# Gated slot attention: first half transposed into column tiles, second half in row tiles

### What does this kernel compute?

```python
def _gsa(q, k, v, s, g):
    def step1(hk, t):
        q_t, k_t, s_t, g_t = t
        hk = hk * jnp.exp(g_t)[:, :, None, :] + k_t[..., :, None] * s_t[..., None, :]
        ok = jnp.einsum('bhk,bhkm->bhm', q_t, hk)
        return (hk, ok)
    _, ok = jax.lax.scan(step1, hk0, (q, k, s, g))
    qv = jax.nn.softmax(ok, axis=-1)
    def step2(hv, t):
        qv_t, s_t, v_t, g_t = t
        hv = hv * jnp.exp(g_t)[..., :, None] + s_t[..., :, None] * v_t[..., None, :]
        ov = jnp.einsum('bhm,bhmv->bhv', qv_t, hv)
        return (hv, ov)
    _, ov = jax.lax.scan(step2, hv0, (qv, s, v, g))
    return ov
...
log_f = jax.nn.log_sigmoid(f).reshape(b, n, H, M)
s = 1.0 - jnp.exp(log_f)
ov = _gsa(tm(q), tm(k), tm(v), tm(s), tm(log_f))
out = tm(ov).reshape(b, n, d) * jax.nn.sigmoid(gate)
```

### What was edited?

In the first half, the slots are now scaled before the transposes (Z, in the buffer X), for first and second halves at once: a row of a second half holds only the decay, that of a first half the slots times the decay. Z is the stationary operand, in two column tiles of 64, and only the 64 masked columns of second halves move; the output has slots on its partitions and tokens along, and is summed in accT, which is turned back at the end on top of the own term, in PSUM. The own term is a product of att and the slots on GpSimd. ScalarE's transposed copy of Z serves both halves of the stage. In the second half the zero-padded pairs become two row tiles of 64 rows with 64 columns moved, the queries of a level are one product on VectorE, and ScalarE copies the results of levels 0 and 1.

```diff
+TOKEN_BANKS, TURNED_BANKS = (6, 7), (4, 5)
+POOL_MASKS = 2
+def out_bank(l, b):
+    return b if l == LEVELS - 1 else l % 2
...
-        AM = a1.take(2 * B * HG * S).rearrange("p (s g t) -> p s g t", s=2, g=B * HG)
+        AM = a1.take(B * HG * S).rearrange("p (s g t) -> p s g t", s=2, g=B * HG)
         X = a1.take(2 * B * SLOTS).rearrange("p (s n) -> p s n", s=2)
-        Y = a1.take(2 * B * SLOTS).rearrange("p (s n) -> p s n", s=2)
-        acc = a1.take(B * SLOTS)
+        YT = a1.take(B * SLOTS).rearrange("p (s q t) -> p s q t", s=2, q=8)
+        own = a1.take(B * SLOTS)
+        accT = a1.take(B * SLOTS).rearrange("p (q t) -> p q t", q=8)
+        qk = a1.take(B * S)
...
         Bt = Fl[:, 0:2].rearrange("p l b n -> p (l b n)").rearrange("p (g t) -> p g t", t=S)
-        qpair = Fl[:, 2:4].rearrange("p l b n -> p (l b n)").rearrange("p (s q j t) -> p s q j t", s=2, q=8, j=2)
-
-        sT = X.rearrange("p s n -> p (s n)")[:, 0:1024].rearrange("p (g t) -> p g t", g=8)
-        qvT = X.rearrange("p s n -> p (s n)")[:, 1024:2048].rearrange("p (g t) -> p g t", g=8)
+        QC = Fl[:, 2].rearrange("p b n -> p (b n)").rearrange("p (s q t) -> p s q t", s=2, q=8)
+        qvT = X.rearrange("p s n -> p (s n)")[:, 0:1024].rearrange("p (g t) -> p g t", g=8)
...
-        def masked_products(engine, i):
-
-            l = ORDER[i]
+        def masked_columns(engine, l):
             reached(engine, "at_second")
-            engine.wait_ge(st("am_clear"), 1)
-            if i >= 2:
...
+            if l >= 3:
+                engine.wait_ge(st("out_ready"), l - 1)
+            engine.tensor_tensor(AM[:, l % 2].rearrange("p g (k w) -> p g k w", w=S >> (l + 1)), halves_of(AT, l, 1),
+                                 pick_of(l), ALU.mult).then_inc(mark(f"am_{l}") if l <= POOL_MASKS else st("am_dve"), 1)
+        def queries_of(engine, l):
             if l >= 2:
                 engine.wait_ge(st("b_psum"), l - 1)
-            r, w = slice(64 * j, 64 * j + 64), S >> (l + 1)
-            engine.tensor_tensor(qpair[r, l % 2, :, j, :].rearrange("p q (k w) -> p q k w", w=w),
-                                 halves_of(FT[r, :, l, :], l, 1), halves_of(qvT[r], l, 1), ALU.mult)\
-                .then_inc(st(f"qpair_{j}"), 1)
-
+            engine.tensor_tensor(QC[:, l % 2].rearrange("p q (k w) -> p q k w", w=S >> (l + 1)),
+                                 halves_of(FT[:, :, l, :], l, 1), halves_of(qvT, l, 1), ALU.mult)\
+                .then_inc(st("qc_ready"), 1)
...
-            pool.memset(AM.rearrange("p s g t -> p (s g t)")[:, 2 * B * S:], 0.0).then_inc(st("am_clear"), 1)
-            for i in POOL_TURNS:
...
+            pool.wait_ge(st("qk_ready"), 2)
+            pool.tensor_tensor(qk[:, :], qT[:, :], kT[:, :], ALU.mult).then_inc(mark("qk_prod"), 1)
+            pool.memset(accT[:, :, 0:64], 0.0).then_inc(mark("acc_clear"), 1)
+            for l in range(1, POOL_MASKS + 1):
+                masked_columns(pool, l)
+            reached(pool, "sg_s")
+            pool.tensor_tensor(own.rearrange("p (g m) -> p g m", m=M), sg_s.rearrange("p (g m) -> p g m", m=M),
+                               att.unsqueeze(2).broadcast_to([P, B * HG, M]), ALU.mult).then_inc(mark("own_ready"), 1)
+            pool.wait_ge(st("z_ready"), 2)
+            pool.memset(Bt, 0.0).then_inc(mark("bt_clear"), 1)
+            reached(pool, "slot_exp_1")
+            reached(pool, "tok_open_1")
+            pool.tensor_tensor(own[:, :], fb[:, :], sg_s[:, :], ALU.mult).then_inc(mark("slot_ps"), 1)
...
-            for i, (kind, a, c) in enumerate(DECAYS):
-                act.wait_ge(st("decay_psum"), i + 1)
...
+            def level_decays(l):
+                for b in range(B):
+                    act.wait_ge(st("decay_psum"), 2 * l + b + 1)
+                    act.activation(Fl[:, l, b, :], PS[:, TOKEN_BANKS[b], :], ACT.Exp).then_inc(st("decay_ready"), 1)
+            level_decays(0)
+            for l in range(LEVELS):
+                if l + 1 < LEVELS:
+                    level_decays(l + 1)
+                for b in range(B):
+                    act.wait_ge(st("ft_psum"), 2 * l + b + 1)
+                    act.activation(FT[:, 4 * b:4 * b + 4, l, :], PS[:, TURNED_BANKS[b], :].rearrange("p (q t) -> p q t", q=4),
+                                   ACT.Copy).then_inc(st("ft_ready"), 1)
+            for b in range(B):
+                reached(act, f"slot_sub_{b}")
+                act.activation(fb[:, b * SLOTS:(b + 1) * SLOTS], lf[:, b * SLOTS:(b + 1) * SLOTS], ACT.Exp)\
+                    .then_inc(mark(f"slot_exp_{b}"), 1)
+            for b in range(B):
+                reached(act, f"qvT_psum_{b}")
                 act.activation(qvT[:, 4 * b:4 * b + 4, :].rearrange("p g t -> p (g t)"), PS[:, 6 + b, :], ACT.Copy)\
-                    .then_inc(st("qvT_ready"), 1)
+                    .then_inc(mark(f"qvT_{b}"), 1)
+            reached(act, "bt_clear")
+            for l in range(2):
+                act.wait_ge(st("b_psum"), l + 1)
+                for n in range(1 << l):
+                    w = S >> (l + 1)
+                    s = slice(2 * w * n, 2 * w * n + w)
+                    act.activation(Bt[s, :, 2 * w * n + w:2 * w * (n + 1)],
+                                   PS[s, 2 * l:2 * l + 2, :].rearrange("p a (q k w) -> p (a q) k w", q=8, w=w)[:, :, n, :],
+                                   ACT.Copy).then_inc(mark(f"b_copied_{l + n}"), 1)
...
+            reached(pe, "qk_prod")
+            for b in range(B):
+                mm = pe.matmul(PS[:, 6, 256 + b * HG:256 + (b + 1) * HG], qk[:, b * P:(b + 1) * P], hsel, start=True, stop=True)
+            mm.then_inc(mark("att_psum"), 1)
...
-            def decay(i):
-
...
+            def tokens(l):
+                for b in range(B):
+                    if l:
+                        pe.wait_ge(st("decay_ready"), 2 * l - 1 + b)
+                    pe.matmul(PS[:, TOKEN_BANKS[b], :], seg[:, l * P:(l + 1) * P], lf[:, b * SLOTS:(b + 1) * SLOTS],
                               start=True, stop=True).then_inc(st("decay_psum"), 1)
-                else:
-                    r, n = c * 4, 4 - c
...
+            def level_turned(l):
+                pe.wait_ge(st("z_ready"), l + 1)
+                for b in range(B):
+                    if l:
+                        pe.wait_ge(st("ft_ready"), 2 * l - 1 + b)
+                    for i in range(4):
+                        q = 4 * b + i
+                        mm = pe.transpose(PS[:, TURNED_BANKS[b], i * P:(i + 1) * P], X[:, l % 2, q * P:(q + 1) * P], ident)
+                    mm.then_inc(st("ft_psum"), 1)
+            def level_out(l):
+                if l > POOL_MASKS:
+                    pe.wait_ge(st("am_dve"), l - POOL_MASKS)
+                elif l:
+                    reached(pe, f"am_{l}")
+                if l >= 2:
+                    pe.wait_ge(st("out_used"), l - 1)
+                r = slice(0, 64 if l == 0 else P)
+                for q in range(8):
+                    if l == LEVELS - 1 and q == 4:
+                        pe.wait_ge(st("out_used"), l)
+                    for j in range(2):
+                        g = 2 * q + j
+                        mm = pe.matmul(PS[64 * j:64 * j + 64, out_bank(l, q // 4), q * 64:(q + 1) * 64],
+                                       X[r, l % 2, g * M:(g + 1) * M], AM[:, l % 2, g, :] if l else AT[r, g, 64:P],
+                                       start=True, stop=True, skip_group_check=True, tile_position=(0, 64 * j))
+                    if q == 7 or (q == 3 and l == LEVELS - 1):
+                        mm.then_inc(st("out_ready"), 1)
+            tokens(0)
+            tokens(1)
+            for l in range(LEVELS):
+                level_turned(l)
+                level_out(l)
+                if l + 2 < LEVELS:
+                    tokens(l + 2)
+                if l == 1:
+                    reached(pe, "own_ready")
+                    for b in range(B):
+                        pe.matmul(PS[:, 2 + b, :], ident, own[:, b * SLOTS:(b + 1) * SLOTS], start=True, stop=False,
+                                  skip_group_check=True).then_inc(mark(f"tok_open_{b}"), 1)
+            for b in range(B):
+                reached(pe, f"acc_{b}")
+                for i in range(4):
+                    mm = pe.matmul(PS[:, 2 + b, i * P:(i + 1) * P], accT[:, 4 * b + i, :], ident, start=False, stop=True,
+                                   skip_group_check=True)
+                mm.then_inc(mark(f"tok_psum_{b}"), 1)
+            pe.wait_ge(st("decay_ready"), 2 * LEVELS)
             for b in range(B):
                 keep_busy(7, 5 - 3 * b)
-                pe.wait_ge(st("slot_exp"), b + 1)
+                reached(pe, f"slot_exp_{b}")
                 for g in range(4 * b, 4 * b + 4):
                     mm = pe.transpose(PS[:, 6 + b, (g % 4) * P:(g % 4 + 1) * P], fb[:, g * P:(g + 1) * P], ident)
-                mm.then_inc(st("qvT_psum"), 1)
-            reached(pe, "sT_ready")
```

(168 more changed lines are left out.)

37 lines of the change are left out of this document (4 added, 33 removed).

### What did one profiled run look like?

One profiled execution on the slowest core, in us unless ns is written; L12 is line 12 of the kernel. 1 busy time (PEld: TensorE's weight loads), 2 busy tenths in 40 slices (PEclk: granted clock), 3 DMA queues, 4 the chain that ended last, 5 costly groups with the idle time before them and its releaser, 6 DMA issues. The chain is left out here.

```text
span 571.8 us, 11571 instructions
## 1 busy us (share of the span) xinstructions
PE 510.2 (89%) x4563; PEld 316.4 (55%) x4574; DVE 353.7 (62%) x885; ACT 312.9 (55%) x604; POOL 136.5 (24%) x128
## 2 busy tenths in 40 slices
PE   5898899999898999889899789999997999878897
PEld 2642444444544779575555335575542567535697
DVE  4866888887036568875766775545766554573412
ACT  3866877777638332621665654445873545053542
POOL 4302820001031130553355600004770000010000
PEclk9999999999999999987899999999998999999999
DMA  8455456100000000000000000000000000340000
GB/s 328 91 118 123 96 94 226 67 3 2 3 1 1 0 2 1 1 1 1 0 1 1 0 1 2 1 2 1 0 2 0 1 2 2 136 214 1 1 2 9
DMA packets 4369, 21.97 MB, mean 38 GB/s; under 512 B 1086, under 2 KB 1606, under 8 KB 3286
## 3 DMA queue, kind: packets, MB, share of 16 engines
q1 hardware_dynamic: 4156, 20.72, 12.3%
q0 software_dynamic: 160, 0.52, 0.4%
HBM read 14.29 MB, written 0.13 MB: 25 GB/s over the span
## 5 line engine op out<-in xcount | busy, mean ns | idle before, releaser
L1666 DVE CUSTOM_DVE_ANT_0 mask<-PS,maskq 128x512 bf16<-128x512 f32 x128 | 83.0, 688 | 20.7 <-PE PS L1016 16.9
L710 ACT ACTIVATE mask<-PS 128x512 f32<-128x512 f32 x128 | 74.3, 596 | 20.0 <-PE PS L1056 15.5
L601 POOL TENSOR_TENSOR tiny<-tiny,halves 128x8 f32<-128x8 f32 x34 | 55.7, 1638 | 94.5 <-DVE tiny L1822 94.4
L1945 DVE CUSTOM_DVE_ANT_0 R<-PS,mask 128x512 f32<-128x512 f32 (+1 forms) x60 | 33.8, 608 | 29.0 <-PE PS L1337 28.8
L1337 PE MATMUL PS<-R 64*128 64x512 f32 (+1 forms) x160 | 40.6, 593 | 3.8 <-DVE tiny L1945 3.6
L782 ACT ACTIVATE R<-PS 128x512 f32<-128x512 f32 x34 | 20.3, 597 | 38.4 <-PE PS L1254 36.7
L1072 PE MATMUL PS<-mask,R 128*9 128x128 f32 x1024 | 40.7, 274 | 0.0
L1364 PE MATMUL PS<-R 128*64 128x128 f32 x544 | 38.5, 280 | 0.1
L1364 PEld LDWEIGHTS PS<-R 128*64 128x64 f32 x544 | 28.9, 136 | 17.3 <-ACT R L834 7.9
L838 ACT ACTIVATE R<-R,tiny 128x2176 f32<-128x2176 f32 x12 | 25.2, 2101 | 23.6 <-DVE tiny L1952 23.6
L518 POOL TENSOR_TENSOR tiny<-tiny,halves 128x2 f32<-128x2 f32 x10 | 7.3, 728 | 124.0 <-DVE tiny L1581 124.0
(11 more groups left out here) (329 smaller groups left out, 998.5 us busy)
## 6 DMA issues: line engine op xcount, KB each, us to landing
R<-R SPq DMA_DIRECT2D x96, 64.0 KB
R<-in_w_dram SPq DMA_DIRECT2D x1, 4608.0 KB, 13.7
w<-in_w_dram SPq DMA_DIRECT2D x1, 2989.5 KB, 12.5
w_ctx<-in_ctxT_dram SPq DMA_DIRECT2D x4, 512.0 KB, 5.5
rows<-in_rows_dram SPq DMA_DIRECT2D x1, 996.0 KB, 10.5
c<-in_c_dram SPq DMA_DIRECT2D x1, 647.5 KB, 7.8
w<-in_c_dram SPq DMA_DIRECT2D x1, 576.0 KB, 8.6
R<-R POOLq DMA_DIRECT2D x2, 256.0 KB, 6.0
```

The source lines that it names most:

```text
L601: pool.tensor_tensor(rnk1[:, n % 2, :], ssk1[:, n % 2, :], halves[:, 0:8], ALU.pow).then_inc(st("krn"), 1)
L710: act.activation(PT0[:, i % 3, :], PS[:, P2_BANKS[i % 3], :], ACT.Exp).then_inc(st("exp0"), 1)
L1666: v.tensor_tensor_reduce(junk[:, i % 2, :], PS[:, P1_BANKS[i % 3], :], maskq[:, c * 512:(c + 1) * 512], 1.0, LOWEST, ALU.add, ALU.max, mx0 ...
L1945: v.tensor_tensor_reduce(SC[m % 6][:, k * 512:k * 512 + n], PS[:, 2 * (u % 2) + j, 0:n], mask1[:, pair // PAIRS1, k * 512:k * 512 + n], 1. ...
```

### How long did it take before?

| what | value |
| --- | --- |
| time, median of 3 (lowest, highest) | 572.14 us (570.94, 573.0) |
| profiled execution: its own time, span | 573.94 us, 571.8 us |
| mean granted clock of TensorE | 0.984 |
| busy: TensorE, VectorE, ScalarE, GpSimd | 510.2, 353.7, 312.9, 136.5 us |
| segment products begin, slots' maxima subtracted (first half) | 178.9 us, 232.6 us |
| output products begin (end of the second half) | 260.25 us |
| VectorE, one operation on 128x1024, on 128x512 | 1.22 to 1.28 us, 0.69 us |

### What happened to the run time?

Run time went down by 3.2%.

The kernel takes 554.05 us (median, 551.8 to 555.56) against 572.57 us of the kernel before beside it: ratio 0.9675, interval 0.963 to 0.9719, 18.5 us less. The profiled execution took 555.56 us with a span of 553.7 us; the mean granted clock was 0.977 (before 0.984).

A forecast was written before the change was run, and what follows sets the result against it. TensorE was taken to bound the first half of the gated attention; 572.1 - 9 (first half) - 8 (second half) = 555, less 1 us of that gain for waits across engines, gave 556 us, range 549 to 565.

The forecast's parts named there:

- the main mechanism: First half of the gated attention: TensorE bounds it, and cheaper products take 11.5 us off TensorE.
- the stages behind: Stages after the gated attention: claimed not to depend on when it ends.
- The term for a level: First half: a level's 32 TensorE instructions cost at most 2.3 us, estimated 2.0, instead of 3.68 us for 16 products.
- a neighbouring shape: Products with 128x64 stationary and 128 columns moved, 38.5 us / 544 = 71 ns an instruction, used to size a first-half level.
- The gain of the first half: First half: counted as 9 us less, with TensorE losing 11.5 us and VectorE taking over as the limit.
- more serial: First half: start and tail are more serial, one reason to count 9 us rather than TensorE's 11.5 us.
- The second half was put at 8 us: Second half, from first query product to output products: 17.5 us instead of 25.5 us.
- The rate of the row tiles: Second half: row tiles overlap, so a level's 32 TensorE instructions take 1.9 us, as before.
- Its sum for this half: Second half: two short query products, seven levels at 2.0 and a last merge of 2.43 make 17.5 us.
- GpSimd's half products: Second half: GpSimd's half products held the first level back by 5 us in the kernel before.
- The way to slower: Second half: row tiles without overlap cost 12 us more, the halved clock another 20; ends near 580 us; slower 0.04.
- Fewer fillers: Second half, in the slower case: with fewer fillers the granted clock falls to half over the products, another 20 us.

### Why was the prediction right in the total, and where its steps missed?

The prediction was 556 us (549 to 565); measured were 554.05 us, against 572.57 us before. The direction and the main mechanism held. The two halves gave 13.9 and 6.8 us where 9 and 8 were forecast, and 2.6 us of that did not reach the span, where 1 us was allowed and the stages behind were said not to depend on when this one ends: the output products, the first of them, took 5.40 us instead of 4.20, at a lower granted clock. That the total came within 2 us is partly luck, since these errors have opposite signs.

**The main cause is TensorE's cheaper levels in the first half of the gated attention.** There TensorE had hardly any slack: about 2.5 us of idle time in 53.7. A level's 16 products took 3.68 us with 128 columns loaded and 64 moved, and take 1.15 us with 64 columns loaded in alternating column tiles and 64 moved. Seven levels save 17.7 us at full clock; the eighth set (3.68) and the turning of the slots (1.04) go too, while opening the accumulation costs 1.88 and turning the sum back 2.05: 18.5 us less on TensorE, of which this half of the stage shows 13.9 (53.7 to 39.8 us). The whole first half was not put back alone; that it is the larger part is read from these stage times. With the second half's zero-padded pairs and GpSimd's share put back, the kernel still took 554.17 us: what the row tiles give, up to 3.8 us in the second half's own stretch, does not show in the kernel's time beside the dips of the clock.

VectorE's work shrank with it, which the prediction did not count as a condition. In the kernel before, VectorE waited for TensorE's products at every level:

```profile
215.09 1.28 DVE L1743 SCALAR_TENSOR_TENSOR R<-PS,c,R 128x1024 f32<-128x1024 f32 x1 [1.75 <-PE PS L1200]
...
218.81 1.22 DVE L405 TENSOR_TENSOR R<-R,c 128x1024 f32<-128x1024 f32 x1
```

So cheaper work on VectorE alone could have gained little there. But its four operations of such a level took 1.28 + 1.23 + 1.23 + 1.22 = 4.96 us, and now that two of them are half as wide, a level takes it 3.87 us. I estimate that with the old ones the levels whose mask is VectorE's could not have come below some 5 us; no run tried it.

**The term for a level was mis-sized.** I took 2.0 us, at most 2.3, from 71 ns an instruction of a neighbouring shape with 128 columns moved; it came out at 1.15. Issued one tile after the other, the new products took 1.90 us and the kernel 557.67 us; alternating, but with 128 columns moved, 1.86 us, 58 ns an instruction, and 559.71 us. The neighbour alternates its column tiles too; why it takes 71 ns is not shown. Only both together give 1.15 us. So of the 2.53 us saved a level, 1.78 come without overlap and 0.75 from the turns. The Trainium skill, on the page TensorEngine Tiling (Array Packing), section Tiling Modes, states that different tiles can load weights and multiply in parallel; by that rule, the runs agree: 1.90 us against 1.15, a factor of 1.65.

**The gain of the first half was put at 9 us and was 13.9.** The level's size explains it, less what the new start costs, which the prediction only hinted at with "more serial". VectorE was put at 4.1 us a level and as the limit only where no segment products are left; it took 3.87 us and worked without a gap while the segment products were still being made, and TensorE, at 3.87 us too, had no gap either. At the start TensorE waits 2.75 us for the first scaled slots: that scaling took 3.03 us with GpSimd at work beside it, where one takes 1.28 us alone. Behind that wait the granted clock was 0.62 of full speed for 9 us. With 12 useless products put into the wait the clock stayed at full speed, the rest of the first half took 30.0 instead of 33.3 us, and the kernel 549.46 us.

The Trainium skill, on the page GPSIMD Engine Reference, section Specifications, states that GpSimd's interfaces to SBUF are shared with VectorE, with contention for VectorE's instructions with two SBUF inputs. The scaling has two such inputs, and its 3.03 us beside GpSimd's product agree with it, though no run took GpSimd's work away.

**The second half was put at 8 us and gave 6.8 (25.5 to 18.7 us).** The rate of the row tiles was right, 1.84 us a level, but the argument for it did not carry. It concluded that row tiles overlap because such instructions followed each other every 254 ns and lasted 593. The untiled products of the first half before do the same, 29.4 us / 256 = 115 ns against 274:

```profile
L1200 PE MATMUL PS<-R 128*128 128x64 f32 x256 | 29.4, 274 | 0.0
```

That the tiles overlap is shown only by taking the turns away, which brought a level from 1.84 to some 3.8 us. Here the prediction was right by luck. Its sum for this half was 17.5 us (two query products, seven levels at 2.0, a last merge of 2.43; they add up to 17.8). Measured, the levels were quicker, but the two query products took 2.20 us instead of 1.4, and the last merge began at 237.37 us, some 0.8 us after VectorE was done with the merge before it (236.58) and TensorE with the last level (236.24): in front of it comes the reciprocal of ScalarE's sums, and VectorE waited 0.61 us for those.

GpSimd's half products were not what they seemed either. I blamed them for 5 us of waiting; put back without VectorE's row products beside them, GpSimd's first two took 3.45 us instead of 6.47, and the level waited 1.95 us. Putting back pairs and GpSimd's share made the stretch 22.5 us, the pairs alone 20.9. So of the 6.8 us, 3.0 came from the dropped row products and from what went with them (ScalarE's merges are in this part and were not tried alone) and 2.2 from the one query product instead of two. The remaining 1.6 went with GpSimd's share, and they are about what three levels lost at a granted clock that fell to 0.50 both there and in the kernel before (7.22 us instead of 5.6); whether GpSimd's share brought that fall is open.

**The way to slower that the prediction named is real, and one loop order away.** It said that row tiles that don't overlap cost 3.7 us a level, 12 us more, and that the clock falls to half for another 20, near 580 us. With the row tiles issued one after the other the first level took some 3.8 us, mostly at full clock, then the granted clock fell to 0.50 and a level took 5.24 us; the kernel took 574.84 us. The stretch of the second half took 41.1 instead of 18.7 us: 22.4 more, not 32, of which I estimate 9 for the clock. The 580 us do not follow from the prediction's own terms either, since 556 + 12 + 20 is 588; the nearness to 574.84 us is luck. Fewer fillers, my reason for the fall, do not bring it by themselves: the changed kernel has the same ones and kept the clock there. What did is open.

### What carries over to other kernels?

Where small products leave half the array's columns or rows unused, swap the operands so that the short side is loaded, move only the columns that count, and alternate the tiles product by product; here, in the first half, leaving out either of the last two cost 0.7 us in each of seven levels, and in the second half the order of two loops decided between 554 and 575 us. Judge a tiled shape by a group with the same number of moved columns, not by a wider neighbour, and do not take instructions that last longer than they are apart as a sign that tiles overlap: untiled ones do so too. Look at what TensorE does while the new chain fills: 2.75 us of idle time cost another 3.3 us by the clock, and fillers brought it back.

### What did the runs show of the hardware?

- Products of 128 rows by 64 loaded columns, 64 moved: 59 ns an instruction in one column tile after the other, 36 ns alternating; with 128 loaded columns 115 ns. With 64 rows and 128 loaded columns: 1.84 us / 32 = 58 ns alternating.
- The granted clock fell to half while TensorE and its weight loads showed busy for the whole window (5.00 of 5 us, 33 products), and stayed full at the same busy share with 92 of the same products. A level took 5.24 us at half clock and some 3.8 at mostly full clock.
- Two GpSimd products of 64x512 took 6.47 us beside VectorE's row products and 3.45 us without them. VectorE's scaling of 128x1024 took 3.03 us beside a GpSimd product and 1.28 us alone.
